# Attention stage of a pair stack: column sums of the exponentials halved by GpSimd, four load buffers, and a later division and projection

**Trace summary.** The page is one execution under the profiler, slowest core; times in us unless marked ns, Lnnn a source line. Parts: engine busy times, 40 slices in busy tenths (PEclk is TensorE's granted clock), DMA queues, the critical chain, the costliest instruction groups (busy, mean ns, idle before and its releaser), DMA issues. The chain is left out here.

```text
span 4494.1 us, 121554 instructions
## 1 busy us (share of the span) xinstructions
PE 4084.1 (91%) x35360; PEld 3364.3 (75%) x35360; DVE 2974.4 (66%) x10981; ACT 3164.0 (70%) x6214; POOL 1884.9 (42%) x3120
## 2 busy tenths in 40 slices
PE   7999999999999999999799958999969996799998
PEld 5777777677777777677577748999857785699997
DVE  4665665665666665665699924777769996177778
ACT  4666666666666666666699935777769996377777
POOL 4333343333333334333344402555554442055556
PEclk8999999999999999999899979999989998899999
DMA  4555555555555555555388879999636776999984
GB/s 115 142 142 147 143 142 146 143 142 146 145 142 144 145 141 145 146 142 136 109 232 234 232 251 344 334 341 334 215 122 204 229 230 208 351 340 334 334 293 137
DMA packets 728658, 910.16 MB, mean 203 GB/s; under 512 B 49056, under 2 KB 413088, under 8 KB 724384
## 3 DMA queue, kind: packets, MB, share of 16 engines
q1 hardware_dynamic: 728480, 908.26, 67.5%
HBM read 471.87 MB, written 234.88 MB: 157 GB/s over the span
## 5 line engine op out<-in xcount | busy, mean ns | idle before, releaser
L251 DVE TENSOR_REDUCE at_row_max<-at_bank_s 128x2 f32<-128x512 f32 x1024 | 701.8, 685 | 293.2 <-PE at_bank_s L368 293.0
L317 ACT ACTIVATE at_pT<-at_bank_sT 128x512 f32<-128x512 f32 x1024 | 581.8, 597 | 42.2 <-PE at_bank_sT L380 35.7
L380 PE MATMUL at_bank_sT<-at_packed 128*128 128x256 f32 x2048 | 520.8, 336 | 0.7 <-ACT at_pT L317 0.5
L225 POOL TENSOR_TENSOR at_var_eps<-at_mean_var,at_eps 128x2 f32<-128x2 f32 x256 | 50.4, 197 | 1083.4 <-DVE at_mean_var L298 1083.4
L324 ACT ACTIVATE at_parts<-at_bank_kq 128x1024 fp32r<-128x1024 f32 x256 | 262.3, 1024 | 303.2 <-PE at_bank_kq L404 303.2
L368 PE MATMUL at_bank_s<-at_packed 96*128 96x256 f32 x2048 | 425.4, 307 | 10.4 <-DMA at_packed<-at_parts 1.0
L219 POOL TENSOR_SCALAR at_xn<-at_x_in,at_mean_var,at_rstd 128x128 f32<-128x128 f32 x512 | 404.1, 798 | 0.5
L292 DVE RECIPROCAL at_recip<-at_bank_o 128x8 f32<-128x8 f32 x256 | 53.1, 208 | 521.7 <-PE at_bank_o L453 521.7
L380 PEld LDWEIGHTS at_bank_sT<-at_packed 128*128 128x128 f32 x2048 | 328.5, 190 | 43.7 <-issue 2.0
L337 ACT ACTIVATE at_heads<-at_bank_o 128x512 f32<-128x512 f32 x256 | 152.8, 597 | 280.1 <-PE at_bank_o L388 280.1
L368 PEld LDWEIGHTS at_bank_s<-at_packed 96*128 96x128 f32 x2048 | 313.8, 191 | 41.7 <-issue 22.4
(11 more groups left out here) (206 smaller groups left out, 11428.9 us busy)
## 6 DMA issues: line engine op xcount, KB each, us to landing
at_packed<-at_parts SPq DMA_DIRECT2D x1024, 192.0 KB, 3.3
ab<-po_ab_out SPq DMA_DIRECT2D x16, 4096.0 KB, 23.3
to_a_in<-ab SPq DMA_DIRECT2D x128, 512.0 KB, 5.2
to_b_in<-ab SPq DMA_DIRECT2D x128, 512.0 KB, 6.8
ab<-pi_ab_out SPq DMA_DIRECT2D x16, 4096.0 KB, 23.6
ti_a_in<-ab SPq DMA_DIRECT2D x128, 512.0 KB, 5.1
ti_b_in<-ab SPq DMA_DIRECT2D x128, 512.0 KB, 6.9
at_x_in<-in_x SPq DMA_DIRECT2D x256, 128.0 KB, 2.9
```

The source lines that it names most:

```text
L251: nc.vector.tensor_reduce(row_max[s.buf(0)][:, :, h], bank_s[h % 2][:].rearrange("p (t k) -> p t k", t=QT), AX_X, ALU.max).then_inc(row_ma ...
L317: nc.scalar.activation(pT[s.buf(-1)][pair][:, t, :, :].rearrange("p h q -> p (h q)"), bank_sT[t][:], ACT.Exp, scale=SCALE).then_inc(p_set, 1)
L380: last = nc.tensor.matmul(bank_sT[t][:, i * T:(i + 1) * T], packed[b][:, h, KEYS, t * P:(t + 1) * P], packed[b][:, h, QUERIES, :], start=T ...
```

**Old kernel.**

| What | Value |
| --- | --- |
| time, median of 3 runs | 4492.48 us (4492.17 to 4494.28) |
| profiled execution, its span | 4495.93 us, 4494.1 us |
| slots of the attention stage begun from 400 to 2000 us | 195, that is 8.2 us each |
| busy in 400 to 1200 us: TensorE, its weight loads | 757.4, 563.3 us |
| the same: VectorE, ScalarE, GpSimd | 483.6, 536.7, 312.8 us |
| granted TensorE clock, DMA share, 400 to 1200 us | 1.00, 0.57 |
| wait of TensorE for `xn`, 400 to 2000 us | 59.7 us (83 times) |
| wait of GpSimd for `x_res`, 400 to 2000 us | 113.8 us (121 times) |
| `x_bias` on GpSimd (128x256), mean of one | 732 ns |

**Task.**

```python
zn = layernorm(z) * ln_g + ln_b                        # z = x[r], 256 tokens x 128
q, k, v = split(zn @ w_qkv + b_qkv)                    # 4 heads of 32
attn = softmax(einsum('qhd,khd->hqk', q, k) / sqrt(32))
out = einsum('hqk,khd->qhd', attn, v)
out = z + out @ w_proj + b_proj
```

**Patch.**

- The ring of `x_in` and that of `x_res` grow from 2 to 4 buffers, and the waits before the loads ask for work that is older (`xn_set` of one row less, `x_bias_set` of two rows less). The place of the loads in the stream of SyncE is unchanged.
- GpSimd adds the two key halves of the exponentials (`p_sum`, two additions of 128x512 per slot), and TensorE sums `p_sum` with one run of four matmuls in place of two.
- On VectorE the statistics (`bn_stats`) move from behind `y` to between the first and the second maximum. The reciprocal moves from the end of the slot to behind the second maximum, and the multiplication for `attT` from behind the first maximum to behind the fourth.
- On TensorE the transpose of the sums moves into the next slot, behind `scores(1)`; the matmuls that turn the reciprocals go behind `scoresT(3)` and write to `bank_v`; the projection takes place one slot later, and so do `y` and the store.
- On ScalarE the high split goes behind the first exponential, and the copy of the heads behind that of the negative maxima.

```diff
--- before.py
+++ after.py
@@ -55,7 +55,7 @@
         w_raw, w_gain, bias, w_part, w = (sb(n, [P, 3 * D]) for n in ("w_raw", "w_gain", "bias", "w_part", "w"))
         wp, proj_bias = sb("wp", [P, D]), sb("proj_bias", [P, D])
 
-        x_in = [sb(f"x_in{i}", [P, QT, D]) for i in range(2)]
+        x_in = [sb(f"x_in{i}", [P, QT, D]) for i in range(4)]
         stats = [sb(f"stats{i}", [P, QT, 6]) for i in range(2)]
         mean_var = [sb(f"mean_var{i}", [P, QT, 2]) for i in range(2)]
         var_eps = [sb(f"var_eps{i}", [P, QT]) for i in range(2)]
...
@@ -151,9 +153,9 @@
                 sp.dma_start(proj_bias[:], b_proj.rearrange("(a c) -> a c", a=1).to_broadcast([P, D])).then_inc(w_loaded, 16)
 
                 def slot(sp, s):
-                    if s.has(-4):
-                        sp.wait_ge(y_set, s.row(-3))
-                        sp.dma_start(out_v[s.row(-4)], y[s.buf(-4)][:]).then_inc(y_stored[s.buf(-4)], 16)
+                    if s.has(-5):
...
@@ -162,11 +164,11 @@
                             sp.dma_start(packed[to][0:PARTS, h, :, :].rearrange("p a t -> p (a t)").bitcast(F32),
                                          parts[b][HD * h:HD * (h + 1), :, :].rearrange("p n t -> p (n t)").bitcast(F32)).then_inc(packed_moved[to], 16)
                     if s.has(-1):
-                        wait(sp, x_bias_set, s.row(-2))
-                        sp.dma_start(x_res[s.buf(-1)][:], x_v[s.row(-1)]).then_inc(res_loaded[s.buf(-1)], 16)
+                        wait(sp, x_bias_set, s.row(-4))
+                        sp.dma_start(x_res[s.buf(-1, 4)][:], x_v[s.row(-1)]).then_inc(res_loaded[s.buf(-1, 4)], 16)
                     if s.has(5):
-                        wait(sp, xn_set, s.row(4))
-                        sp.dma_start(x_in[s.buf(5)][:], x_v[s.row(5)]).then_inc(x_loaded[s.buf(5)], 16)
+                        wait(sp, xn_set, s.row(3))
+                        sp.dma_start(x_in[s.buf(5, 4)][:], x_v[s.row(5)]).then_inc(x_loaded[s.buf(5, 4)], 16)
 
                 all_slots(sp, slot)
                 for i in range(2):
@@ -207,18 +209,24 @@
                     if s.has(3):
                         pool.wait_ge(rstd_set, s.row(4))
                         wait(pool, zT_done, s.row(2))
-                    if s.has(-2):
-                        b = s.buf(-2)
-                        pool.wait_ge(res_loaded[b], (s.turn(-2) + 1) * 16)
-                        wait(pool, y_set, s.row(-3))
-                        nc.gpsimd.tensor_tensor(x_bias[b][:], x_res[b][:], proj_bias[:].rearrange("p (a c) -> p a c", a=1).to_broadcast([P, QT, D]),
+                    if s.has(-3):
+                        b, b4 = s.buf(-3), s.buf(-3, 4)
...
                     if s.has(3):
                         b = s.buf(3)
...
                                                            ALU.subtract, ALU.mult)
                         last.then_inc(xn_set, 1)
+                    if s.has(-1):
+                        for pair in range(H // 2):
+                            halves = pT[s.buf(-1)][pair][:].rearrange("p t h q -> p t (h q)")
+                            pool.wait_ge(p_set, s.row(-1) * UNITS + QT * (pair + 1))
+                            wait(pool, pv_done, s.row(-2))
+                            nc.gpsimd.tensor_tensor(p_sum[s.buf(-1)][pair][:], halves[:, 0, :], halves[:, 1, :], ALU.add).then_inc(p_added, 1)
                     if s.has(4):
                         b = s.buf(4)
...
@@ -252,11 +260,16 @@
                                                     AX_X, ALU.max).then_inc(row_max_set, 1)
 
                     maximum(0)
+                    if s.has(4):
+                        b = s.buf(4)
+                        dve.wait_ge(x_loaded[s.buf(4, 4)], (s.turn(4, 4) + 1) * 16)
+                        for t in range(QT):
+                            last = nc.vector.bn_stats(stats[b][:, t, :], x_in[s.buf(4, 4)][:, t, :])
+                        last.then_inc(stats_set, 1)
+                    maximum(1)
                     if s.has(-3):
-                        dve.wait_ge(recip_turned, s.row(-2))
-                        wait(dve, proj_done, s.row(-3))
-                        nc.vector.tensor_tensor(attT[:], bank_o[:, SUM], heads[:, OUT], ALU.mult).then_inc(att_set, 1)
-                    maximum(1)
+                        dve.wait_ge(sums_turned, s.row(-2))
+                        nc.vector.reciprocal(recip[:], bank_o[:, SUM].rearrange("p (t h d) -> p t h d", t=QT, h=H)[:, :, :, 0]).then_inc(recip_set, 1)
                     if s.has(2):
                         b = s.buf(2)
                         dve.wait_ge(hi_split, s.row(3))
@@ -265,20 +278,18 @@
                         nc.vector.tensor_tensor(parts[b][:, K_LO:Q_LO - 1:Q_LO - K_LO, :], bank_kq[:].rearrange("p (a t) -> p a t", a=2),
                                                 parts[b][:, K_HI:Q_HI + 1:Q_HI - K_HI, :].bitcast(F32), ALU.subtract).then_inc(lo_split, 1)
                     maximum(2)
-                    if s.has(-3):
-                        b = s.buf(-3)
-                        dve.wait_ge(proj_done, s.row(-2))
-                        dve.wait_ge(x_bias_set, s.row(-2))
-                        wait(dve, y_stored[b], s.turn(-3) * 16)
+                    if s.has(-4):
+                        b = s.buf(-4)
+                        dve.wait_ge(proj_done, s.row(-3))
+                        dve.wait_ge(x_bias_set, s.row(-3))
+                        wait(dve, y_stored[b], s.turn(-4) * 16)
                         nc.vector.tensor_tensor(y[b][:], bank_v[:, QT * D:2 * QT * D].rearrange("p (t c) -> p t c", t=QT), x_bias[b][:],
                                                 ALU.add).then_inc(y_set, 1)
-                    if s.has(4):
-                        b = s.buf(4)
-                        dve.wait_ge(x_loaded[b], (s.turn(4) + 1) * 16)
-                        for t in range(QT):
-                            last = nc.vector.bn_stats(stats[b][:, t, :], x_in[b][:, t, :])
-                        last.then_inc(stats_set, 1)
                     maximum(3)
+                    if s.has(-3):
+                        dve.wait_ge(recip_turned, s.row(-2))
+                        wait(dve, proj_done, s.row(-3))
+                        nc.vector.tensor_tensor(attT[:], bank_v[:, QT * D:2 * QT * D], heads[:, OUT], ALU.mult).then_inc(att_set, 1)
                     if s.has(0):
                         b = s.buf(0)
                         if s.has(4):
...
-                    if s.has(-2):
-                        dve.wait_ge(sums_turned, s.row(-1))
-                        nc.vector.reciprocal(recip[:], bank_o[:, SUM].rearrange("p (t h d) -> p t h d", t=QT, h=H)[:, :, :, 0]).then_inc(recip_set, 1)
...
@@ -317,13 +325,13 @@
                             nc.scalar.activation(pT[s.buf(-1)][pair][:, t, :, :].rearrange("p h q -> p (h q)"), bank_sT[t][:], ACT.Exp,
                                                  scale=SCALE).then_inc(p_set, 1)
 
+                    exps(0)
                     if s.has(2):
                         act.wait_ge(kq_done, s.row(3))
                         if s.has(0):
                             act.wait_ge(packed_moved[s.buf(0, 4)], (s.turn(0, 4) + 1) * (16 * PACK_DMAS))
                         nc.scalar.activation(parts[s.buf(2)][:].rearrange("p (a n) t -> p a n t", a=2)[:, :, 0:BLOCKS:2, :],
                                              bank_kq[:].rearrange("p (a n t) -> p a n t", a=2, n=1).to_broadcast([P, 2, 2, T]), ACT.Identity).then_inc(hi_split, 1)
-                    exps(0)
                     exps(1)
                     exps(2)
                     if s.has(3):
...
                     exps(3)
-                    if s.has(-2):
-                        act.wait_ge(pv_done, s.row(-1))
-                        wait(act, att_set, s.row(-2))
-                        nc.scalar.activation(heads[:], bank_o[:], ACT.Identity).then_inc(heads_copied, 1)
                     if s.has(0):
                         act.wait_ge(maxT_done, s.row(1))
                         nc.scalar.activation(packed[s.buf(0, 4)][MAX_ROWS, :, QUERIES, :],
                                              bank_T[MAX_ROWS, T:2 * T].rearrange("p (a t) -> p a t", a=1).to_broadcast([HD, H, T]), ACT.Copy,
                                              scale=-1.0).then_inc(neg_max_set, 1)
+                    if s.has(-2):
+                        act.wait_ge(pv_done, s.row(-1))
+                        wait(act, att_set, s.row(-2))
+                        nc.scalar.activation(heads[:], bank_o[:], ACT.Identity).then_inc(heads_copied, 1)
                     if s.has(2):
                         act.wait_ge(v_done, s.row(3))
                         wait(act, pv_done, s.row(-1))
...
@@ -406,18 +407,23 @@
                     scoresT(0)
                     scores(1)
                     if s.has(-3):
-                        pe.wait_ge(att_set, s.row(-2))
+                        pe.wait_ge(heads_copied, s.row(-2))
```

(78 more changed lines are left out.)

**Effect.** Change in run time: +2.1%.

| Kernel | Time, median | Ratio to before (95% interval) |
| --- | --- | --- |
| before, same chip | 4493.38 us | |
| changed | 4586.33 us (4581.89 to 4594.51) | 1.0208 (1.0190 to 1.0225) |

What follows compares the result with a forecast made beforehand. The prediction took TensorE to set the pace before, at 8.2 us a slot, and a ring through the `x_in` load after, at 8.91 us; 256 times 0.7 us is 180 us more, so 4492 becomes about 4670 us, range 4600 to 4750.

Steps and rivals of the forecast that it cites:

- a ring of one slot: Attention stage: low split, packing issues, `x_in` load, landing, statistics, second maximum, reciprocal, next split; forecast 8.91 us against 8.2 before.
- VectorE would wait for the load in every slot: Statistics on VectorE: claimed to wait for DMA at every slot, where before they began 4.7 us after the issue, with slack.
- The four buffers for `x_in`: Loads on SyncE: claimed that four buffers do not help, since the issue is held by its place in the queue.
- The size, 0.71 us a slot and 4670 us: Whole kernel: 8.91 us a slot against 8.2, taken as 256 times 0.7 us, 180 us more than 4492.
- the sum of the ring: Attention stage, one slot: 3.86 us split to issue, 2.9 landing, 0.1 semaphore, 0.47, 0.69, 0.21, and 0.68 split; 8.91 us.
- the stretch on VectorE from the statistics to the split: VectorE, within the slot: statistics 0.47 us, second maximum 0.69 and reciprocal 0.21, each counted at full length.
- The landing: Load of `x_in`, from issue to statistics: 2.9 us for landing and an estimated 0.1 us for the semaphore.
- TensorE's savings: Column-sum matmuls in the attention stage: half go, saving about 0.52 us per slot, on an engine busy 757 of 800 us.
- Its wait for `xn`: TensorE in the attention stage: the wait of 59.7 us in 195 slots, or 0.3 us, should go.
- GpSimd's additions would fit beside its other work: GpSimd, each slot: two new additions, estimated at 1.45 us each, fit beside its present 3.2 us.
- The way to the other side: Attention stage: load earlier in the queue, ring under other limits, TensorE's savings in full; 7.5 us, about 4310 us; faster 0.12.

**Why the prediction had the cause right and the size wrong.**

**Main cause.** The change is slower because it closes a ring of one slot, the time in which the pipeline of the attention stage moves on by one of its 256 rows. The load of `x_in` is issued behind the four packing transfers, which wait for VectorE's low split, and VectorE now takes the statistics, which need that load, ahead of the next low split. Before, the statistics stood behind that split and `y`, began 5.2 us after the issue of their load, and did not wait for it. The ring measures 3.85 us from the split to the issue, 2.88 us to the statistics, 1.16 us to the next split and 0.65 us for it, 8.53 us a slot against 8.2 before. 256 times 0.33 is 84 us, and the attention stage ended 84.9 us later; the whole kernel took 4586.33 us against 4493.38 us. With the load alone issued ahead of the packing transfers the changed kernel took 4300.93 us (7.42 us a slot), and with the statistics alone put back behind `y` it took 4302.84 us. The kernel before with nothing but the statistics moved took 4661.29 us.

**That the time would rise, because VectorE would wait for the load in every slot: right.** VectorE stood idle before the statistics for 331.2 us in 188 slots. The four buffers for `x_in` did not help, as foreseen, since the load was held by its place in SyncE's stream and not by a full buffer: with two buffers and the statistics alone moved, the issue followed the split by the same 3.86 us. No run changed the number of buffers alone. The Trainium skill, page "DMA: Bandwidth & Descriptors", section "Anatomy of one DMA — SWDGE (gpsimd) path", says that DMA engines do not wait on semaphores and that any such wait takes place on the sequencer that issues. This trace agrees: SyncE, which issues the packing transfers and waits for the split before them, issued the load of `x_in` 3.78 to 3.93 us behind the end of the split in every slot, though nothing that the load needs comes from the split.

**The size, 0.71 us a slot and 4670 us, range 4600 to 4750: wrong.** The slot grew by 0.33 us, and the time ended 14 us below the range. The step that failed is the sum of the ring, 8.91 us forecast and 8.53 us measured. Its largest error is the stretch on VectorE from the statistics to the split. It was taken as the sum of three durations, 0.47 + 0.69 + 0.21 = 1.37 us. But each of these instructions starts before the recorded end of the one ahead: in the changed kernel the statistics start at 1018.27 and last 0.48 us, the maximum starts at 1018.67, the reciprocal at 1019.26 although the maximum lasts 0.68 us, and the split at 1019.38. By starts that is 1.11 us in a usual slot, 1.16 on average. The trace of the kernel before has the same overlap: `y` starts at 1001.04 and lasts 0.41 us, and the statistics start 0.33 us after it.

```profile
1001.04 0.41 DVE L273 TENSOR_TENSOR at_y<-at_bank_v,at_x_bias 128x256 f32<-128x256 f32 x1
1001.37 0.47 DVE L279 BATCH_NORM_STATS2 at_stats<-at_x_in 128x6 f32<-128x128 f32 x2
```

The landing was taken 0.12 us too long (2.9 plus an estimated 0.1 for a semaphore, 2.88 measured for both), the split 0.03 us too long. Together these make 0.37 us a slot, and 256 times 0.37 is 95 us. The forecast was only 84 us too high, since the whole kernel lost 93 us and the attention stage 84.9 us. Of the other 8 us, 3 us arise behind the stage in the two profiled executions, which differ by 88 us, and the rest is within the spread of the changed kernel's runs (4581.89 to 4594.51 us). The Trainium skill, page "VectorE: DVE Perf Modes", section "The DRAIN you can't avoid", says that the next operation does not start until the pipeline is empty, and that one that is not held starts earlier. Which of the two holds for these instructions no run here shows. By the records the next one starts 0.08 to 0.09 us before the recorded end, so the recorded length is not the distance between starts.

**That TensorE's savings would not show: right, though the saving itself was taken too large.** Halving the matmuls of the sums was to save 0.52 us a slot, half of their time. The sums took TensorE 128.5 us in 187 slots, from 204.1 us in 195, which is 0.69 us a slot from 1.05, so 0.36 us was saved. Part of the gap is the granted clock, which was lower in some slots of the changed kernel: in a slot at full clock the sums took 0.64 us. Its wait for `xn` is no longer among its waits. Its busy time fell from 757.4 to 641.2 us in 800, while the slot grew. With the ring open the saving does show: the early load gave 4300.93 us with GpSimd's additions and 4403.43 us without them.

**That GpSimd's additions would fit beside its other work: right.** They took 1.27 us each, against the estimated 1.45. With them taken out of the changed kernel and the old sums put back it took 4605.74 us, no faster. It was 0.3% slower, with the load landing 0.07 us later in each slot.

**The way to the other side, 7.5 us a slot and about 4310 us if the load came earlier in the queue: near in its numbers, wrong as a case of this kernel.** With the load issued earlier the slot was 7.42 us and the time 4300.93 us. That the numbers agree is in part luck. The forecast's own savings, 0.52 us for the sums and 0.3 us for the wait for `xn`, give 7.4 us a slot and not 7.5, and the sums were worth 0.43 us there. The other 0.36 us of the fall from 8.21 us remained without the additions (7.85 us a slot); which part of the new order gave it was not tested.

**Open.** What holds the slot at 7.42 us once the ring is open was not pinned down. TensorE's sums are part of it, since the longer sums cost 0.43 us a slot there. The waits of that kernel in 400 to 2000 us (total us, times, longest) point to a loop between VectorE and TensorE, with ScalarE's high split in it:

```profile
DVE at_row_max L259 <- PE at_bank_s L376: 307.1, 416, 1.3
...
PE at_bank_v L443 <- DVE at_y L286: 151.5, 209, 0.9
DVE at_parts L278 <- ACT at_parts L333: 110.7, 205, 0.7
```

In each slot VectorE waits about 1.5 us for scores and 0.5 us for the high split, and TensorE 0.7 us for `y`. No run tested this loop.

**What to carry to other kernels.**

When an operation that consumes a load moves earlier on its engine, follow the load back through the issuing queue: if it is issued behind transfers that wait for work which now stands behind the consumer, a ring closes. Here four buffers for the load did not open it, but moving the issue did, and so did moving the consumer back. Add up such a ring from start to start of neighbouring instructions, not from their recorded lengths: three short VectorE instructions were 0.21 to 0.26 us less than the sum of their lengths. Where a load is moved up in a queue right behind other transfers, count on part of the gain going into a later landing, here 0.31 of 0.90 us.

**What the runs showed of the hardware.**

GpSimd's addition of 128x512 f32 took 1.27 us, less than twice its 0.73 us for 128x256.

TensorE's granted clock was 1.00 in 400 to 1200 us before and 0.97 in the changed kernel, where the engine waited more. Two slots of the changed kernel's timeline show it: the same 16 matmuls of 128x256 took 1.96 us and 1.07 us.

```profile
1004.14 1.96 PE L396 MATMUL at_bank_o<-at_pT,at_v 128*32 128x256 f32 x16
...
1012.76 1.07 PE L396 MATMUL at_bank_o<-at_pT,at_v 128*32 128x256 f32 x16
```

From 1003 to 1007 us the granted clock was 0.57, most of it at the lower level of 1.2 GHz, and from 1011.8 to 1014.2 us it was 1.00. TensorE had stood 1.02 us idle before its matmuls at 1001.63 and 0.73 us before those at 1003.32. Behind the slower slot the next low split waited 0.50 us for ScalarE's high split; such waits are 6.4 us in 21 of the 187 slots. Within the ring, all such delays between statistics and split, whatever their cause, are at most the 0.05 us by which the mean from statistics to split (1.16) stands above its usual value (1.11), 13 us in 256 slots.
